# Weighted values of an attention head in two groups of four key tiles instead of four groups of two

## The edit

The values of key tiles 0 to 3 are issued together after tile 6, and those of key tiles 4 to 7 together after tile 2 of the head after; before, two key tiles each were issued after tiles 4, 6, 0 and 2. Nothing else is different.

```diff
-    VALUES_NEXT = {4: (0, 1), 6: (2, 3)}
-    VALUES_AFTER = {0: (4, 5), 2: (6, 7)}
+    VALUES_NEXT = {6: (0, 1, 2, 3)}
+    VALUES_AFTER = {2: (4, 5, 6, 7)}
```

## The program it belongs to

```python
scores = jnp.einsum('bhqd,bhkd->bhqk', query, key_) / jnp.sqrt(jnp.float32(D_K))
scores = scores + rel_bias.transpose(2, 0, 1)[None]
scores = jnp.where(mask, scores, -1000000000.0)
attn = jax.nn.softmax(scores, axis=-1)
x = jnp.einsum('bhqk,bhkd->bhqd', attn, value)
```

## The kernel as it stood

| what | before |
|---|---|
| time, median of 3 runs | 2107.98 us (2106.82 to 2109.37) |
| profiled execution: time / span | 2107.98 us / 2106.4 us |
| PE, DVE, ACT busy, share of the span | 98%, 70%, 60% |
| PE, DVE, ACT busy, 420 to 1100 us | 677.91, 602.81, 624.82 us of 680 |
| granted clock of TensorE, 420 to 1100 us | 1.00 |
| bias tiles (L879) between 800 and 1100 us | 152 |
| weight load of the scores (L975), mean | 97 ns |
| bias L879 / copy L895 on VectorE, mean | 1220 / 679 ns |
| exponential L916 / copy L929 on ScalarE, mean | 1149 / 568 ns |

### One profiled run, no edit

One profiled execution on the slowest core, in us unless ns is written; L12 is line 12 of the kernel. 1 busy time (PEld: TensorE's weight loads), 2 busy tenths in 40 slices (PEclk: granted clock), 3 DMA queues, 4 the chain that ended last, 5 costly groups with the idle time before them and its releaser, 6 DMA issues. The chain is left out here.

```text
span 2106.4 us, 44956 instructions
## 1 busy us (share of the span) xinstructions
PE 2072.5 (98%) x14482; PEld 1164.2 (55%) x14482; DVE 1477.7 (70%) x2467; ACT 1262.6 (60%) x2199; POOL 257.3 (12%) x547
## 2 busy tenths in 40 slices
PE   8999999999999999999999999799999999999999
PEld 5455546666666666666666666444444444444444
DVE  5655538888888888888888888565455555545442
ACT  4333339999999999999999999433233232323221
POOL 1100001211221121121121121100000000000000
PEclk9999999999999999999999999899999999999999
DMA  7766574333333333433433333353333343423200
GB/s 214 201 169 171 142 212 145 109 104 116 117 104 110 123 104 106 124 106 102 128 104 103 124 109 95 131 189 122 128 117 127 117 139 105 160 103 126 80 21 20
DMA packets 261813, 259.41 MB, mean 123 GB/s; under 512 B 152272, under 2 KB 202576, under 8 KB 261712
## 3 DMA queue, kind: packets, MB, share of 16 engines
q1 hardware_dynamic: 241744, 213.62, 32.7%
q0 software_dynamic: 20032, 45.30, 7.1%
HBM read 216.20 MB, written 42.47 MB: 123 GB/s over the span
## 5 line engine op out<-in xcount | busy, mean ns | idle before, releaser
L879 DVE CUSTOM_DVE_ANT_0 biased<-ps_attend,skew 128x1024 f32<-128x1024 f32 x512 | 624.2, 1220 | 117.7 <-PE ps_attend L975 98.0
L916 ACT ACTIVATE probs<-biased,neg_max 128x1024 f32<-128x1024 f32 x512 | 588.1, 1149 | 71.0 <-DVE neg_max L879 53.2
L992 PE MATMUL ps_attend<-exchange,probs 128*128 128x128 f32 x4096 | 553.3, 275 | 4.6 <-ACT probs_T L929 1.1
L992 PEld LDWEIGHTS ps_attend<-exchange,probs 128*128 128x128 f32 x4096 | 472.7, 141 | 138.6 <-ACT probs_T L929 29.7
L1175 ACT ACTIVATE hidden<-ps_feed,b1T 128x512 f32<-128x512 f32 x128 | 88.0, 687 | 506.5 <-PE ps_feed L1347 506.4
L1347 PE MATMUL ps_feed<-xT,w_cut 128*128 128x512 f16 x1536 | 349.8, 379 | 1.4 <-DVE xT L1237 1.4
L1357 PE MATMUL ps_feed<-w_cut,h_cut 128*128 128x512 f16 x1536 | 350.9, 379 | 0.0
L929 ACT COPY probs_T<-ps_attend 128x512 f32<-128x512 f32 x576 | 321.1, 568 | 15.2 <-PE ps_attend L992 15.2
L975 PE MATMUL ps_attend<-k_parts,q_parts 128*128 128x512 f16 x1024 | 310.0, 385 | 4.4 <-issue 3.6
L895 DVE COPY probs_T<-ps_attend 128x512 f32<-128x512 f32 x448 | 304.3, 679 | 1.3 <-PE ps_attend L992 1.2
L955 PE MATMUL ps_attend<-probs_T,v_head 128*32 128x256 f32 x4096 | 273.7, 385 | 0.6 <-DVE o_head L868 0.6
(11 more groups left out here) (92 smaller groups left out, 1554.4 us busy)
## 6 DMA issues: line engine op xcount, KB each, us to landing
weights_in<-in_w SPq DMA_DIRECT2D x128, 512.0 KB, 4.2
skew<-rel_scratch SPq DMA_DIRECT2D x64, 960.0 KB, 4.7
q_parts<-q_scratch SPq DMA_DIRECT2D x128, 128.0 KB, 2.6
k_parts<-k_scratch SPq DMA_DIRECT2D x128, 128.0 KB, 2.8
c_in<-in_ctx SPq DMA_DIRECT2D x8, 1024.0 KB, 6.1
x_in<-in_x POOLq DMA_DIRECT2D x8, 1024.0 KB, 7.9
k_scratch<-qk_cut SPq DMA_DIRECT2D x32, 256.0 KB, 3.2
v_scratch<-v_out SPq DMA_DIRECT2D x32, 256.0 KB, 4.1
```

The lines of the kernel that those rows point to most:

```text
L879: dve.tensor_tensor_reduce(out=biased[:, t % 4], in0=ps[:, 2 * (t % 2):2 * (t % 2) + 2].rearrange("p b k -> p (b k)"), in1=skew[:, p, at:a ...
L916: act.activation(probs[:, unit % 4], biased[:, unit % 4], ACT.Exp, bias=neg_max[:, col:col + 1], scale=-1.0, accum_out=row_sum[:, par, uni ...
L992: ins = pe.transpose(bank[:, k * P:(k + 1) * P], probs[:, (t - LAG) % 4, kt * P:(kt + 1) * P], exchange[:])
```

## Timing with the edit

The edit cost 2.3% of the run time.

The changed kernel takes 2154.93 us (median of 4, 2154.13 to 2158.28); the kernel before took 2108.64 us beside it. The ratio is 1.0228, 95% interval 1.0215 to 1.0241: 46.3 us slower.

The account below looks back on a forecast made before the run. The prediction took TensorE, held at its three banks by slower VectorE and ScalarE, to bound attention. Its chains summed to 16.9 us a head, taken as 16.6: 0.8 us more in 64 heads, 52 us, so 2160 us, range 2115 to 2190.

Parts of the forecast that it names:

- Slower, by some 50 us, since TensorE would be stopped at its three banks: Attention: without values after tiles 0 and 4, TensorE stops at its three banks; 52 us more, slower at chance 0.81.
- The saving of two groups: TensorE in attention: two entries and two exits of the weighted-value form fewer, worth about 0.4 us per head.
- The chain from the scores of tile 7 to the end of the values after tile 2: First stretch of a head: bias, next bias, exponential, copy, bank and last half; values start at 6.2, end at 8.1 us.
- The chain from tile 3 to the end of the values after tile 6: Second stretch of a head: 1.07 to the first copy, ScalarE's row 4.8, halves and entry 1.0, values 1.9 us.
- ScalarE's row of three copies, two exponentials and two copies more: ScalarE from the first copy of tile 3: these copies and exponentials in sequence, put at 4.8 us.
- The terms around it: Second stretch, besides ScalarE's row: 1.07 to the first copy, 1.0 for two halves and entry, 1.9 us for values.
- 16.6 us a head instead of the sum of 16.9: Whole head in attention: summed 16.9 us, lowered to 16.6 because some waits may overlap; 0.8 us above 15.8.
- VectorE and ScalarE then starve: Behind the values of four key tiles: both engines run out of work, as they already did for 0.73 us.
- run four tiles ahead: TensorE with no values after tiles 0 and 4: gets four tiles ahead, until its three banks stop it.
- The other side: Attention: banks give enough slack, TensorE stays the only limit, 0.4 us less per head, 2082 us; faster at chance 0.14.

## Looking back

### Why the prediction was right

**The main cause.** Four groups of values per head had kept TensorE's score and transpose work at the pace of VectorE and ScalarE. With two groups, TensorE runs through tiles without values, 1.31 us each, faster than the 1.75 us at which VectorE starts one bias after another, and must wait for the PSUM banks of its turned halves. They come free only with a copy, and ScalarE put that copy behind an exponential of 1.15 us. TensorE's waits rose from 0.46 to 1.69 us a head (its own work, measured with the bias and the exponential on a quarter of the keys, where it never waits, takes 15.44 and 14.96 us; the kernels took 15.90 and 16.65), against 0.48 us saved. With nothing but that order on ScalarE turned round, the changed kernel went from 2154.93 to 2107.16 us, the kernel before from 2107.68 to 2095.79 us: the loss by the change went from 46.3 to 11.4 us. All of the 0.75 us a head stood between the scores of tile 7 and those of tile 3, 8.18 us against 7.43, and with copies first that stretch took 7.42. With the bias and the exponential cut to a quarter of the keys the same change made the kernel 29.8 us faster (2079.18 to 2049.40 us).

**Slower, by some 50 us, since TensorE would be stopped at its three banks: right.** Forecast was 2160 us, measured 2154.93 us, within the range of 2115 to 2190.

**The saving of two groups, put at 0.4 us a head: right, a little small.** It was 0.48 us, the 15.44 less the 14.96 us of a head on a quarter of the keys. The Trainium skill, in TensorEngine Tiling (Array Packing), Key Properties, says that a change of tiling mode drains TensorE; the 0.24 us per group taken away agrees with it, though no run split it into a drain and the weight load that shows on leaving.

**The chain from the scores of tile 7 to the end of the values after tile 2 (a bias, the next bias, exponential, copy, bank free, last half): right.** In the trace of the changed kernel the values, put at 6.2 us, came at 6.32 (912.52 to 918.84); they were to last 1.9 and took 1.87 us. The whole stretch was 8.18 us against 8.1.

**The chain from tile 3 to the end of the values after tile 6: right in kind, too long.** The sum gave 8.8 us, and it took 8.47, just as much as before. The term that was too large is ScalarE's row of three copies, two exponentials and two copies more, put at 4.8 us: it took 4.48 (905.13 to 909.61), as neighbouring instructions overlap and a copy ahead of an exponential costs 0.47 us from start to start (907.39 to 907.86). The terms around it held: 1.08 us to the first copy, 1.04 for the last two halves and the step into the values, 1.87 for the values themselves. Nor has this stretch a fixed length: with only key tiles 0 to 3 put together it took 8.83 us, where ScalarE entered it 0.39 us further behind (its first copy 1.47 instead of 1.08 us after the scores).

**16.6 us a head instead of the sum of 16.9, since some waits "may overlap": in part luck.** The prediction named no wait that does. The trace has 16.65 us because of that one row of ScalarE. The step from 15.8 was then 0.8 and not the 0.75 us measured from 15.90, and times 64 that is most of the 5 us by which the forecast is high.

**"VectorE and ScalarE then starve" behind the values of four key tiles, as part of the cost: the weak step.** They do starve there, for 1.59 and 1.02 us. But with ScalarE's copies put ahead of its exponentials they starved as long (up to 1.6 and 1.0 us), and 34.9 of the 46.3 us lost by the change were gone. What cost time was TensorE held at its banks by the order on ScalarE; the prediction counted the exponential in its chain, but did not name that order. Nor did TensorE run four tiles ahead: it ran freely through two (tiles 7 and 0) and waited in the next two, 0.50 us in tile 1 and 0.49 in tile 2.

**The other side, 2082 us if the banks give enough slack: it has the right saving, and its condition did not hold.** The banks did stop TensorE. A gain of that size (29.8 us, where 0.4 us a head would be 26) came only with the bias and the exponential on a quarter of the keys.

### What to carry to other kernels

Work that an engine does between two dependent tiles is also what gives the engines behind it time to free its buffers: before putting such work together, count how many tiles the engine can run through without it, and which copy frees the buffer that it wants then. In the engine that frees the buffers, put the copy ahead of long work that nobody waits for yet; here that order alone was worth 11.9 us before the change and 47.8 us after it. And two halves of such a change may not add up: 37.3 and 23.7 us alone, 46.3 together.

### What the runs showed beyond that

TensorE was busy for 677.91 of 680 us in the attention before, 99.7%, and yet 0.46 of 15.90 us a head were waits, 3%: neighbouring matmuls overlap in the trace (eight turns of 275 ns each take 1.04 us), so a wait of 0.26 us in their midst is drawn as one longer bar (1.30 us) and leaves little idle time. The distance between starts tells more than the busy time. The Trainium skill, in Perfetto Trace Analysis, Optimization Strategy, reads a gap that repeats on the engine that should be saturated as a sign that there may be too few buffers; such a gap did repeat here, 72 times in 18 heads behind ScalarE's copy, and with the same three banks, freed earlier by copies put first, it was 19 times in 19 heads; in all, TensorE's waits fell from 1.69 to 0.94 us a head. Whether a fourth bank would do as well wasn't tried.
